# Limits and differences of the spread moved to TensorE, in five blocks of rows, with middle and reach read from products of the paths

## What was changed

In the rows of stage 2:

- The blocks are now 7, 7, 7, 7 and 4 rows, so that one block with its padding (7 times 65 is 455) fits a PSUM bank of 512.
- `stops` runs on PE: two bfloat16 products with an identity matrix add the padded `even` and the padded `yu` in bank 0 or 1. `yu` is now written with one element of padding. The long scan of `spread` takes this bank as its third operand.
- The differences of the first four blocks are formed on PE as well (`step_by_tensor`: `F` shifted by one column times the identity, minus `F`), and ACT copies them from bank 6 or 7 into `dF`. The last block's stay on DVE (`step_by_vector`).
- The weight blocks are issued at rows 8, 10, 12, 15, 17, 19 and 22 (table `split_at`), and the last three during the walk back. They turn in three banks instead of five.
- PE's swap of the last row waits for the fourth `F` too, since that scan reads the bank into which the swap writes.
- The walk back waits for `dF` block by block.

At the end of stage 2 PE sums the two copies of `Wd` in bank 0 and forms their difference in bank 1 (with `apart`, the negative of `both`): four products for two. DVE reads `middle` from the one and `reach` from the other, two instructions each. `bounds` and its four instructions are gone. Stage 3's engines now wait only for `middle`; `mask` waits for `reach`, as does the first use of bank 1. On POOL eight small instructions prepare the constants (`mirror` columns 4 to 6, `apart`, `one_b`, `less_b`, `even_pad`).

```diff
-            ROWS = [slice(0, 16), slice(16, 28), slice(28, 32)]
+            ROWS = [slice(0, 7), slice(7, 14), slice(14, 21), slice(21, 28), slice(28, 32)]
...
-            LOW = bank[2:5] + bank[6:8]
+            LOW, STOP, STEP = bank[2:5], bank[0:2], bank[6:8]
...
-                after(dve, m_up[r.stop - 1])
-                m_stop[k] = dve_done(dve.tensor_tensor(stop[:, r, 1:], yu[:, r, :], even[:, None, :].to_broadcast([P, n, T]), ALU.add))
+                o = STOP[k % 2][:, 0:n * (T + 1)]
+                after(pe, m_pads, m_mirror, m_F.get(k - 2))
+                pe_done(pe.matmul(o, one_b[:, :], even_pad[:, None, :].to_broadcast([P, n, T + 1]), start=True, stop=False))
+                after(pe, m_up[r.stop - 1])
+                m_stop[k] = pe_done(pe.matmul(o, one_b[:, :], yu[:, r, :].rearrange("q i j -> q (i j)"), start=False, stop=True))
...
-                flat = [a[:, r, :].rearrange("q i j -> q (i j)") for a in (F, gate2, stop)]
-                m = dve_done(dve.tensor_tensor_scan(*flat, 0.0, ALU.max, ALU.min))
-                after(dve, m)
+                flat = [a[:, r, :].rearrange("q i j -> q (i j)") for a in (F, gate2)]
+                m_F[k] = dve_done(dve.tensor_tensor_scan(*flat, STOP[k % 2][:, 0:n * (T + 1)], 0.0, ALU.max, ALU.min))
+
+            def step_by_tensor(k):
...
+                o = STEP[k % 2][:, 0:n * T]
+                after(pe, m_F[k], m_dF.get(k - 2))
+                pe_done(pe.matmul(o, one_b[:, :], F[:, r, 1:], start=True, stop=False))
+                m = pe_done(pe.matmul(o, less_b[:, :], F[:, r, 0:T], start=False, stop=True))
+                after(act, m)
+                m_dF[k] = act_done(act.copy(dF[:, r, :].rearrange("q i j -> q (i j)"), o))
...
-            stops_at = {r.stop + 1: k for k, r in enumerate(ROWS)}
+            stops_at = {r.stop: k for k, r in enumerate(ROWS) if r.stop < HT2}
...
+            split_at = {8: 0, 10: 1, 12: 2, 15: 3, 17: 4, 19: 5, 22: 6}
+            first = len(split_at)
+            step_at = {r.stop + 5: k for k, r in enumerate(ROWS) if r.stop + 5 <= HT2}
...
-            after(pe, m_row, m_mirror)
+            after(pe, m_row, m_mirror, m_F[len(ROWS) - 2])
             m_sw = pe_done(pe.matmul(SW[:, 0:T + 1], swap[:, :], last, start=True, stop=True))
+            stops(len(ROWS) - 1)
+            step_by_tensor(len(ROWS) - 2)
...
             spread(len(ROWS) - 1)
+            step_by_vector(len(ROWS) - 1)
...
+                after(dve, m, m_dF[row_block[i]] if i in row_block else None)
...
+                if i % 2 == 0:
+                    k = first + (HT2 - 2 - i) // 2
+                    if k < splits:
+                        high_part(k)
+                    if first < k <= splits:
+                        low_part(k - 1)
...
+            pe_done(pe.matmul(WT[:, 0:Q], lines[0], both[:, :], start=True, stop=False))
+            m_sum = pe_done(pe.matmul(WT[:, 0:Q], lines[1], both[:, :], start=False, stop=True))
+            pe_done(pe.matmul(SW[:, 0:Q], lines[0], apart[:, :], start=True, stop=False))
+            m_paths = pe_done(pe.matmul(SW[:, 0:Q], lines[1], both[:, :], start=False, stop=True))
...
-                m_bounds = dve_done(dve.tensor_scalar(bounds[r, :, :], wt[r, :, :, h2], mirror[r, 2:3], mirror[r, 3:4], ALU.mult, ALU.add))
+                m_mid = dve_done(dve.tensor_scalar(middle[r, :], sums[r, :, h2], mirror[r, 4:5], mirror[r, 5:6], ALU.mult, ALU.add))
             stage2_end = [m_paths] + [(t.sem, t.n) for t in (dve_done, act_done, pool_done)]
+            after(dve, m_paths)
+            for h2 in range(2):
+                r = slice(h2 * T, (h2 + 1) * T)
+                m_reach = dve_done(dve.tensor_scalar(reach[r, :], gaps[r, :, h2], mirror[r, 6:7], 0.125, ALU.mult, ALU.add))
```

More of the change, by code:

```diff
@@ L100, in program @@
         cn = sb("cn", [P, NT, D])
-        bounds = sb("bounds", [P, 2, NT])
+        middle = sb("middle", [P, NT])
+        reach = sb("reach", [P, NT])
         def fetch_table(func):
@@ L150, in program @@
         crossing = sb("crossing", [P, T])
-        mirror = sb("mirror", [P, 4])
+        mirror = sb("mirror", [P, 7])
+        apart = sb("apart", [P, Q], BF16)
+        one_b = sb("one_b", [P, P], BF16)
+        less_b = sb("less_b", [P, P], BF16)
+        even_pad = sb("even_pad", [P, T + 1], BF16)
         pool_done(pool.memset(R[:, 0, :], BIG))
@@ L673, in program @@
             m = pool_done(pool.memset(mirror[a * HT2:(a + 1) * HT2, 3:4], (2 * T if a == 3 else T) - 0.5))
-        m_mirror = m
+        after(pool, m)
+        pool_done(pool.tensor_scalar(mirror[:, 4:5], mirror[:, 2:3], -0.5, None, ALU.mult))
+        pool_done(pool.tensor_scalar(mirror[:, 5:6], mirror[:, 3:4], -1.0, None, ALU.mult))
+        pool_done(pool.tensor_scalar(mirror[:, 6:7], mirror[:, 2:3], 0.5, None, ALU.mult))
+        pool_done(pool.tensor_scalar(apart[:, :], both[:, :], -1.0, None, ALU.mult))
+        pool_done(pool.tensor_copy(one_b[:, :], ident[:, :]))
+        pool_done(pool.tensor_scalar(less_b[:, :], ident[:, :], -1.0, None, ALU.mult))
+        pool_done(pool.memset(even_pad[:, 0:1], 0.0))
+        m_mirror = pool_done(pool.tensor_copy(even_pad[:, 1:], even[:, :]))
         after(pool, m_mirror)
@@ L724, in keep_busy @@
                     pe_done(pe.matmul(bank[5][:, :], warm[:, 0:P], warm[:, :], start=True, stop=True))
-            m_nl, m_up, m_gate, m_stop, m_dF = ({} for _ in range(5))
+            m_nl, m_up, m_gate, m_stop, m_F, m_dF = ({} for _ in range(6))
             hi_flat, lo_flat = (w[:, :, :].rearrange("p e h -> p (e h)") for w in (w13_hi, w13_lo))
             raw_flat = w13_sb[:, :, :].rearrange("p e h -> p (e h)")
-            LOW = bank[2:5] + bank[6:8]
+            LOW, STOP, STEP = bank[2:5], bank[0:2], bank[6:8]
             splits = -(-NE * 2 * HID // CW)
@@ L781, in program @@
             SW, WT = bank[1], bank[0]
-            for i in range(HT2 + 2):
+            split_at = {8: 0, 10: 1, 12: 2, 15: 3, 17: 4, 19: 5, 22: 6}
+            first = len(split_at)
+            step_at = {r.stop + 5: k for k, r in enumerate(ROWS) if r.stop + 5 <= HT2}
+            for i in range(HT2 + 1):
                 before, here = R[:, i % RR, :], R[:, (i + 1) % RR, :]
@@ L794, in program @@
                                                             BIG if i else 0.0, ALU.min, ALU.add))
-                    m_up[i] = dve_done(dve.tensor_tensor(yu[:, i, :], before[:, 1:], before[:, 0:T], ALU.is_lt))
+                    m_up[i] = dve_done(dve.tensor_tensor(yu[:, i, 1:], before[:, 1:], before[:, 0:T], ALU.is_lt))
                 if i in gates_at:
@@ L805, in program @@
                         low_part(k - 1)
-                if i == 16 + splits - 4:
-                    low_part(splits - 1)
+                if i == 24:
+                    low_part(first - 1)
                 if i in stops_at:
@@ L885, in program @@
         pay = sb("pay", [P, NT, ROW])
-        middle = sb("middle", [P, NT])
-        reach = sb("reach", [P, NT])
         shift = sb("shift", [P, NT])
@@ L902, in program @@
         TOTAL = ROUTE[:, 384:384 + NE]
-        m = dve_done(dve.tensor_tensor(middle[:, :], bounds[:, 0, :], bounds[:, 1, :], ALU.add))
-        m2 = dve_done(dve.tensor_tensor(reach[:, :], bounds[:, 1, :], bounds[:, 0, :], ALU.subtract))
-        after(dve, m)
-        m_mid = dve_done(dve.tensor_scalar(middle[:, :], middle[:, :], -0.5, None, ALU.mult))
-        after(dve, m2)
-        m_reach = dve_done(dve.tensor_scalar(reach[:, :], reach[:, :], 0.5, 0.125, ALU.mult, ALU.add))
         OWN = 2
```

30 lines of the change are left out of this document (17 added, 13 removed).

## The program it belongs to

```python
D = pairwise_euclidean(ctx, layernorm(x))      # 64 x 64 per sequence
R[i, j] = D[i, j] + min(R[i-1, j], R[i, j-1], R[i-1, j-1])
# walk back from (63, 63) to (0, 0): at each cell go to the least of
# diagonal, up, left (in this order at ties)
expanded[j] = sum of ctx[i] over the cells (i, j) of that walk
x = x + expanded
```

## Baseline

| what | us |
|---|---|
| median of 3 runs | 292.62 |
| lowest and highest | 292.35, 292.64 |
| profiled execution, its own time | 292.49 |
| span of the profile, first to last instruction | 291.2 |
| busy: PE, DVE, ACT, POOL | 251.9, 200.4, 149.6, 145.7 |
| mean granted TensorE clock, share of full | 0.944 |

### Profiler output for the unedited kernel

The page is one execution under the profiler, slowest core; times in us unless marked ns, Lnnn a source line. Parts: engine busy times, 40 slices in busy tenths (PEclk is TensorE's granted clock), DMA queues, the critical chain, the costliest instruction groups (busy, mean ns, idle before and its releaser), DMA issues.

```text
span 291.2 us, 5909 instructions
## 1 busy us (share of the span) xinstructions
PE 251.9 (87%) x1498; PEld 189.4 (65%) x1498; DVE 200.4 (69%) x831; ACT 149.6 (51%) x424; POOL 145.7 (50%) x218
## 2 busy tenths in 40 slices
PE   7898999887295039899999889999899999999993
PEld 2456776773142014467686565667899999999982
DVE  4999997761999986989577747575455555555550
ACT  2788989433976203447546332121465556565650
POOL 6937773473000000222147677672067777777777
PEclk9999999999579558999999979999999999999998
DMA  7999931221100000000102122153625444535340
GB/s 196 312 326 388 324 73 43 51 57 46 35 22 0 0 1 0 2 1 0 41 10 77 45 64 91 48 142 95 157 28 67 61 60 65 70 54 66 35 38 3
DMA packets 35688, 23.23 MB, mean 80 GB/s; under 512 B 8400, under 2 KB 32976, under 8 KB 35536
## 3 DMA queue, kind: packets, MB, share of 16 engines
q1 hardware_dynamic: 28020, 18.25, 22.4%
q0 software_dynamic: 6496, 4.24, 10.9%
q10 hardware_dynamic: 1140, 0.36, 0.6%
HBM read 14.60 MB, written 8.57 MB: 80 GB/s over the span
## 4 chain that ended last, share of the span: by engine, by line
PE 53%; DVE 23%; POOL 10%; issue 9%; ACT 2%; DMA 1%; SPq 1%; DVEq 0%; ACTq 0%; POOLq 0%
PE bank L1081 7%; POOL out L1416 7%; PE bank L1083 7%; PE bank L1069 6%; PE bank L1361 5%; DVE bn L165 3%; PE bank L978 3%; PE bank L933 3%; PE bank L979 3%; PE bank L724 3%; PE bank L980 3%; PE bank L1369 2%; DVE R L793 2%; DVE xn L186 2%; PE bank L988 2%
## 5 line engine op out<-in xcount | busy, mean ns | idle before, releaser
L1416 POOL DMA_INDIRECT out<-loan,xs x38 | 58.8, 1549 | 32.6 <-issue 16.9
L178 POOL TENSOR_TENSOR rstds<-ve,half 128x4 f32<-128x4 f32 x24 | 24.8, 1033 | 48.4 <-DVE ve L176 39.2
L1060 POOL DMA_INDIRECT routed<-pay,pos_i x32 | 31.6, 987 | 12.3 <-issue 6.7
L1085 ACT ACTIVATE loan<-bank 128x512 f32<-128x512 f32 (+1 forms) x24 | 14.2, 593 | 38.6 <-PE bank L1081 24.9
L1361 PE MATMUL bank<-w_sb,h_ffn 128*128 (+1 forms) x228 | 31.9, 276 | 1.4 <-ACT h_ffn L1391 1.4
L1400 DVE TENSOR_TENSOR loan<-bank,loan 128x352 f32<-128x352 f32 x38 | 19.9, 525 | 17.3 <-ACT loan L1380 17.2
L1361 PEld LDWEIGHTS bank<-w_sb,h_ffn 128*128 128x128 f32 (+1 forms) x228 | 28.4, 191 | 2.7 <-issue 1.9
L978 PE MATMUL bank<-w_hi,xs_hi 128*128 x76 | 27.8, 365 | 0.8 <-DVE xr L1185 0.8
L1081 PE MATMUL bank<-xT,w_sh 128*128 128x512 f32 (+1 forms) x48 | 26.2, 627 | 0.7 <-ACT xT L973 0.7
L1155 ACT CAST xs_hi<-bank 128x128 fp32r<-128x128 f32 x38 | 10.1, 267 | 31.9 <-PE bank L1361 28.8
L1159 DVE TENSOR_TENSOR xs_lo<-bank,xs_hi 128x128 fp32r<-128x128 f32 x38 | 11.0, 290 | 21.8 <-ACT xs_hi L1155 21.8
(11 more groups left out here) (240 smaller groups left out, 632.1 us busy)
## 6 DMA issues: line engine op xcount, KB each, us to landing
xs<-routed SPq DMA_DIRECT2D x38, 65.0 KB, 2.1
w_sb<-in_w SPq DMA_DIRECT2D x7, 352.0 KB, 8.3
xr<-in_x SPq DMA_DIRECT2D x8, 256.0 KB, 5.5
cn<-in_ctx SPq DMA_DIRECT2D x8, 256.0 KB, 6.3
cT<-in_ctxT SPq DMA_DIRECT2D x8, 256.0 KB, 6.3
out<-xr SPq DMA_DIRECT2D x8, 256.0 KB, 2.5
w_sb<-in_w SPq DMA_DIRECT2D x8, 192.0 KB, 10.4
dist<-d SPq DMA_DIRECT2D x7, 128.0 KB, 2.0
```

The lines of the kernel that those rows point to most:

```text
L178: return pool_done(pool.tensor_tensor(rstds[:, k, s], ve[:, k, s], half[:, s], ALU.pow))
L1060: pool.indirect_dma_start(routed, bass.IndirectOffsetOnAxis(ap=pos_i[:, n:n + 1], axis=0), pay[:, n, :], None, bounds_check=TABLE - 1).the ...
L1416: pool.indirect_dma_start(out_rows, bass.IndirectOffsetOnAxis(ap=xs[:, s % XB, ROW - 1:ROW].bitcast(U32), axis=0), y[:, s % 4, :], None, b ...
```

## Measured

New time over old: 0.9931, so faster.

The changed kernel took 290.13 us in the median of 15 runs (288.19 to 291.39), the kernel before 292.43 us in 15 runs beside it (290.36 to 293.11). The ratio is 0.9931, with a 95% interval of 0.9903 to 0.9959: 2.0 us less by the ratio, 2.3 by the two medians. The profiled execution of the changed kernel took 291.24 us, with a span of 290.0 us.

A forecast was written before the change was run, and what follows sets the result against it. DVE was taken to bound stage 2's rows (27.94 of 28.30 us), PE the stretch from 116.5 us (82.82 of 86.00). 1.82 - 0.4 - 0.05 + 0.1 + 0.5 = 1.97 us off 292.49 gave 290.5 us, range 289.5 to 292.0.

The forecast's parts named there:

- The sum: Whole kernel: 1.82 - 0.4 - 0.05 + 0.1 + 0.5 = 1.97 us gained, so 290.5 us from the profiled 292.49.
- the low clock at the path products: Rival, start of stage 3: PE rests some 2 us, the clock falls, 2.2 us lost, 292.7 us; chance 0.08.
- the tail: Gain at the end of stage 2, taken as 0.5 us; the forecast's own range used 0.6 and 0.1.
- What leaves and what comes to DVE: Rows of stage 2: 6.66 us leave DVE, scans of 455 at 1.10 us come; `meet` starts 1.82 us sooner.
- The wait for the swap: Before `meet`: PE's swap must now follow the fourth scan; without this wait the gain would be some 0.75 us more.
- The fifth block's limits: Behind the swap on PE: two products of 260 columns, hidden by a hair, 0 to 0.15 us, taken as 0.
- The stall at the second block: Its scan waits for gate and limits: 0.1 to 0.7 us by the clock's rise, bounds 0 and 1.4, taken 0.4.
- The walk back: End of stage 2's rows: 31 steps unchanged; four added waits for `dF` cost 0 to 0.2 us, taken 0.05.
- PE's lateness: Behind the walk back: path products come 0 to 0.25 us closer behind DVE if the clock rises sooner; 0.1 gained.
- The end of stage 2: `middle` and `reach` read from PE's products, mask at 114.27 against 114.82: gain 0.5 us, between 0 and 0.6.
- the prediction's own signs of being wrong: Scans of 455 over 1.3 us, the second block's scan waiting over 1.4 us, or a low clock at the path products.
- Stage 3: PE busy 96% there, its work untouched; rival that the gain is given back there: 292.4 us, chance 0.05.

The follow-up runs named there:

- e1: The changed kernel again, no edit: 290.23 us in the median of 12 runs, 0.9933 of the kernel before.
- e3: The changed kernel with PE's swap of the last row writing bank 5, without the wait for the fourth long scan: 288.75 us, 0.9898 of before.
- e4: The changed kernel with the walk back's 16 dummies handed out one for each of its last 16 steps: 288.44 us, 0.9896 of before.
- e7: The changed kernel with seven more dummies on PE in stage 3's rest, ahead of the last group's transposition: 288.34 us, 0.9887 of before.
- e8: The changed kernel with the edits of e3, e4 and e7 together: 287.56 us in the median of 6 runs, 0.9860 of before.
- e5: The changed kernel with the differences of all blocks formed on DVE again: 290.18 us in the median of 10 runs, 0.9947 of before.
- e6: The changed kernel with the limits of all blocks back on DVE, read by the long scan from SBUF: 290.61 us, 0.9950 of before.

## Review

### Why the prediction was right, point by point

**The sum.** 290.5 was forecast from the one profiled execution, 290.13 is the median of 15, 1.97 us of gain forecast and 2.0 measured (0.9931 of 292.43 is 290.4). The agreement is partly luck. The sum took 0.4 us for a stall that was 0 in four of the six profiles with this queue (first profile, e1, e3, e4, e7, e8), and nothing for the low clock at the path products, which cost 1.2 us in one; and the median also depends on how many runs have the low spell of stage 3. Without the stall the sum is 2.37 us; e1, without a low clock at the path products, stands at 2.57 us from row 0's scan to the first add (40.81 us, before 43.38). One slip of arithmetic: with the stall at 0 and the tail at 0.6 the forecast's own range begins at 290.0, not 289.9.

**What leaves and what comes to DVE: right.** The scans of 455 take 1.10 us, as interpolated. `meet` was forecast at 96.84 with the old start of the rows; it is at 96.84 with rows that start 0.12 us sooner and without a stall, so to `meet` the gain is 1.70 against 1.82. From row 0's scan to the walk back it was 101.47 - 73.11 = 28.36 us and is 26.57: 1.79. e5 and e6 give the parts their prices: differences on PE 1.35 us, limits on PE 0.71 us net of the wait that they bring. The two don't add up to the gain, since the swap's wait is counted in both: the four differences alone are 1.80 us (4 times 0.45). With both back on DVE it would be 26.57 + 1.80 + 0.71 = 29.1 us, an estimate from these rows, 0.7 more than before. So the finer blocks by themselves would cost some 0.7 us, and the two moves to PE bring 2.5; a kernel with the finer blocks alone was not run.

**The wait for the swap: right.** Forecast some 0.75 us, measured 0.73, and 0.8 by taking it away (e3). The fifth block's limits were hidden, as taken.

**The stall at the second block: mechanism right, its size too large in most executions.** I took 0.4 us between 0 and 1.4. It was 0 in the first profile and in those of e1, e4 and e8, 0.27 in e3 and 0.47 in e7. The step that was off is the time of the clock's rise: I had it at 4.9 to 6.1 us after PE begins, from two places of one execution. It came 3.0 us after in the first profile (at 80.0), 3.2 in e8, 3.4 in e4, 4.9 in e1, 5.5 in e3 and 5.9 in e7: the two latest rises are the two with a stall, both within the 0.1 to 0.7 of the formula. What I didn't see is the spread of that delay from execution to execution. The Trainium skill says so ("TensorE: Matmul & The Clock Gate", section "Part 1: The HAM clock gate": the transition point varies from run to run of one kernel), and the traces agree: 3.0 to 5.9 us for the same instructions.

**The walk back: right.** Its 31 steps took 10.21 us, before 10.20; the four new waits cost nothing (0.05 taken). PE's lateness: DVE waited 0.61 us for the path products before and 0.34 now, so 0.27 gained where I took 0.1.

**The end of stage 2: right to the mask, wrong behind it in some executions.** To the mask the gain is 0.47 us, 0.5 was forecast. That the eight dummies end just in time held in e1 (aligned product 0.43 us behind the mask) and failed in the first profile (1.66 us). The step that failed there is that the sum left out a low clock at the path products, which stood among the rivals. A low clock there was also one of the prediction's own signs of being wrong, and in the first profile it came, just behind the path products; the time stayed within the range all the same. The rival was described as it came, the 16 dummies at the full clock in 3.4 us (3.63 measured), then a rest of 2 us (1.96), then the fall. It was priced at 2.2 us and cost 1.2: the dummies took 3.47 us instead of 1.89, a part of that was slack, and the low spell was nearly over when the aligned products ran. And its chance was put at 0.08, because the only rest before a fall that I had read was 3.6 us long. In the profiles the fall came in one of four with a rest of 1.96 us. By their times it should be in the 4 of 15 and 2 of 12 runs at 291.2 to 291.6, of which only the first was profiled; for the others it is not shown.

**What I overlooked.** The times of the kernel before lay within 0.3 us in the three runs then shown. With more runs it has two groups 2 us apart. Its trace had shown the cause in stage 3, two pairs of products at half speed behind a rest of 1.8 us, and I didn't ask whether every execution has it:

```profile
168.30 0.65 PE L967 MATMUL bank<-ident,pay 128*128 128x128 f32 x4 [1.77 <-ACT pay L960]
...
169.69 2.05 PE L1081 MATMUL bank<-xT,w_sh 128*128 128x512 f32 x2
171.53 1.81 PE L1083 MATMUL bank<-xT,w_sh 128*128 128x512 f32 x2
```

These rows also speak against the reason for the 0.08: here the clock fell behind a rest of under 2 us. The range held nonetheless, because the ranges of the other unknowns were as wide.

**Stage 3.** Little of the gain was given back there: PE is busy 82.8 of 86.0 us before and 83.1 of 86.3 after, and of the 1.42 us at the first add 1.25 are left at the end.

### What to carry to other kernels

When work moves from the bounding engine to TensorE through PSUM banks, look for whom the bank now ties together: the 0.8 us of the swap's wait came from sharing a bank that another product could have done without. For dummy products that are to keep the clock the spacing matters: handed out at the pace of the engine that is waited for, they cover the rest that a bunch of them leaves (0.27 us of rest instead of 1.96 in e4). That this prevents the fall is shown for a rest that was filled in stage 3 (e7), and only likely for the walk back. And where the times of one kernel fall into groups, find the low spell of the clock that makes them before judging a change of 1 us by a median; the distances of instructions in a profile tell it apart from the change, so long as no low spell lies between them.

### What the runs showed of the hardware that I had not expected

- TensorE's clock falls to 1.2 GHz behind rests of 1.8 to 2.0 us in some executions and not in others of the same kernel (at 110.7 us in the first profile, not in e1, e3 and e7, all with a rest of 1.96 us; in stage 3 in five of eight with a rest of 1.77). Nor does a longer rest always bring it: ahead of the dummies of the walk back PE rested 3.41 us in e7 and the clock stayed up, and it fell in a rest of 2.60 us in e8. The low spells at the path products and in stage 3 of the first profile were 3.4 us long, and one can begin some 2 us after the rest is over: there the rest in stage 3 ended at 166.9 and the clock fell at 168.7.
- The rise is as uneven: 3.0 to 5.9 us after PE began at the same instruction, over six profiles.
- A long scan with its third operand in PSUM takes 1.10 us for 455 elements, the same as with all operands in SBUF (e6). From the 0.69 us of 260 elements and the 1.09 of 455 it is about 2.1 ns an element and 0.15 us an instruction.
